# Front part of a graph-network kernel: order of key compares, partial sums, one table load, one GpSimd subtraction, and the height of two bias products

## What was changed

In the tile loop, the compares of a batch are issued one batch before its units are multiplied. In the inner layer the 24 units from batch 24 to batch 29 are spread over the ten steps, two or three to a step, where four had stood ahead of the layer and two in each step; the compares there, too, come one batch ahead. ScalarE loads the table for Gelu right after the copy of `mT`. GpSimd's subtraction of matrix i, for the first nine, also waits until the compares of batch 2i+4 are done. The two bias products multiply 128 rows, filled up with zeros, where 33 and 34 rows were used.

```diff
+        H1_FROM = SETS * (HOT_FOLD + 2)
+        H1_UNITS = [range(H1_FROM + (SETS * HOT_G - H1_FROM) * i // (2 * NC), H1_FROM + (SETS * HOT_G - H1_FROM) * (i + 1) // (2 * NC)) for i in range(2 * NC)]
+        H1_HOT = {i: b for b in range(HOT_H1, HOT_G + 1) for i in range(2 * NC) if (SETS * (b - 1) - 1) in H1_UNITS[i - 1] or (b == HOT_H1 and i == 0)}
...
# GpSimd
-            pool.memset(sel[0:34, :], 0.0).then_inc(S("sel"), 1)
+            pool.memset(sel, 0.0).then_inc(S("sel"), 1)
...
                 pool.wait_ge(S("w_hi"), i + 1)
+                if i + 1 < NKV:
+                    pool.wait_ge(S("hot"), 2 * i + 5)
                 pool.tensor_tensor(lo, raw, hi, ALU.subtract).then_inc(S("w_lo"), 1)
...
# VectorE
             for i in range(2 * NC):
                 c, f = divmod(i, 2)
-                if f == 0:
-                    hot(HOT_H1 + c)
+                if i in H1_HOT:
+                    hot(H1_HOT[i])
...
             for t in range(NT):
-                if t % 2 == 0:
-                    hot(HOT_G + t // 2)
+                if t % 2 == 0 and HOT_G + t // 2 + 1 < NHOT:
+                    hot(HOT_G + t // 2 + 1)
                 g_out(v, 0, t, t % 4)
...
# ScalarE
             a.activation(mT, ps[:, 2:4, 0:D + 1], ACT.Copy).then_inc(S("mT_in"), 1)
+            a.preload_act_table(ACT.Gelu)
             counts(HOT_FOLD)
...
             a.wait_ge(S("w_lo"), NSPLIT)
-            counts(HOT_FOLD + 2)
             a.wait_ge(S("m1_lo"), 1)
...
-                counts(HOT_H1 + c, 2 * f, 2 * f + 2)
+                for u in H1_UNITS[i]:
+                    count(u)
...
# TensorE
-                    ins = pe.matmul(ps[:, bank, :], sel[0:33, :], brow[0:33, :], start=False, stop=True)
+                    ins = pe.matmul(ps[:, bank, :], sel, brow, start=False, stop=True)
...
             sums(HOT_FOLD + 1)
-            sums(HOT_FOLD + 2)
...
-                sums(HOT_H1 + c, 2 * f, 2 * f + 2)
+                for u in H1_UNITS[i]:
+                    unit(u)
...
-                pe.matmul(bank[:, D:2 * D], sel[0:34, :], bout16[0:34, :], start=False, stop=True).then_inc(S("g"), 1)
+                pe.matmul(bank[:, D:2 * D], sel, bout16, start=False, stop=True).then_inc(S("g"), 1)
```

More of the change, by code:

```diff
@@ L400, in _ @@
         def _(pool):
-            pool.memset(bkv[0:33, :], 0.0)
-            pool.memset(bout[0:34, :], 0.0).then_inc(S("bias0"), 1)
+            pool.memset(bkv, 0.0)
+            pool.memset(bout, 0.0).then_inc(S("bias0"), 1)
             pool.memset(ident, 0.0)
@@ L537, in _ @@
             v.wait_ge(S("bkv_in"), 2 * 16)
-            step(v.tensor_reduce(bsum[0:33], bkv[0:33].rearrange("p (s c) -> p s c", c=HC), AX_X, ALU.add))
-            v.scalar_tensor_tensor(bias_kv[0:33].rearrange("p (s c) -> p s c", c=HC), bsum[0:33].rearrange("p (s o) -> p s o", o=1).to_broadcast([33, 16, HC]),
-                                   -1.0 / HC, bkv[0:33].rearrange("p (s c) -> p s c", c=HC), ALU.mult, ALU.add).then_inc(S("bias"), 1)
+            step(v.tensor_reduce(bsum, bkv.rearrange("p (s c) -> p s c", c=HC), AX_X, ALU.add))
+            v.scalar_tensor_tensor(bias_kv.rearrange("p (s c) -> p s c", c=HC), bsum.rearrange("p (s o) -> p s o", o=1).to_broadcast([P, 16, HC]),
+                                   -1.0 / HC, bkv.rearrange("p (s c) -> p s c", c=HC), ALU.mult, ALU.add).then_inc(S("bias"), 1)
             v.wait_ge(S("consts"), 1)
@@ L985, in _ @@
             a.wait_ge(S("bias"), 1)
-            a.activation(brow[0:33, :], bias_kv[0:33, :], ACT.Copy, scale=WS).then_inc(S("bias_hi"), 1)
+            a.activation(brow, bias_kv, ACT.Copy, scale=WS).then_inc(S("bias_hi"), 1)
             a.wait_ge(S("bias_in"), 16 * BIAS_DMAS)
-            a.activation(bout16[0:34, :], bout[0:34, :], ACT.Copy, scale=WS).then_inc(S("bias_hi"), 1)
+            a.activation(bout16, bout, ACT.Copy, scale=WS).then_inc(S("bias_hi"), 1)
             a.wait_ge(S("consts"), 1)
```

## The program it belongs to

```python
xn = _layernorm(x)                               # 2500 x 256
x = x + gnn(xn, edges) + mix(xn[None])[0]        # 42500 edges
x = x + ffn(_layernorm(x)[None])[0]              # 8 experts, top 2

# gnn, three layers:
#   m = concat([h[dst], h[src] - h[dst]]) @ W + b ; segment mean over dst ; relu ; at the end cat @ Wf + bf
# mix:
qkv = (x @ w_qkv + b_qkv)                        # 8 heads of 32
k, v = _ln(k), _ln(v)
kv = einsum('bhnd,bhne->bhde', k, v) / HW
ret = einsum('bhnd,bhde->bhne', q, kv) + bias
return gelu(ret @ w1 + b1) @ w2 + b2 + bias
```

## The kernel as it stood

| | |
|---|---|
| median of 3 runs | 950.85 us (945.95 to 950.92) |
| the profiled execution's own time | 948.91 us |
| its span in the trace | 947.2 us |
| TensorE busy | 814.1 us, 86% of the span |
| VectorE busy | 549.0 us, 58% |
| ScalarE busy | 389.0 us, 41% |
| GpSimd busy | 192.2 us, 20% |
| mean granted TensorE clock | 0.93 |

### One profiled run, no edit

One profiled execution on the slowest core, in us unless ns is written; L12 is line 12 of the kernel. 1 busy time (PEld: TensorE's weight loads), 2 busy tenths in 40 slices (PEclk: granted clock), 3 DMA queues, 4 the chain that ended last, 5 costly groups with the idle time before them and its releaser, 6 DMA issues.

```text
span 947.2 us, 19389 instructions
## 1 busy us (share of the span) xinstructions
PE 814.1 (86%) x6517; PEld 536.3 (57%) x6518; DVE 549.0 (58%) x1002; ACT 389.0 (41%) x888; POOL 192.2 (20%) x182
## 2 busy tenths in 40 slices
PE   0589966798989999999999999582599999999991
PEld 0455553454434444444444445482499999999980
DVE  7889984555192233112341136778577777777760
ACT  1568866433011112111221124291266666666660
POOL 4401110000001100000001011100234444444441
PEclk9899978999999999999999999855699999999996
DMA  9100000000000000000001233781122332232224
GB/s 288 27 1 1 2 1 1 1 1 2 1 1 0 1 0 1 0 0 0 1 0 45 89 133 115 265 292 42 31 35 44 48 51 44 44 51 49 44 37 124
DMA packets 32268, 45.27 MB, mean 48 GB/s; under 512 B 3284, under 2 KB 28164, under 8 KB 32036
## 3 DMA queue, kind: packets, MB, share of 16 engines
q1 hardware_dynamic: 22936, 32.45, 10.0%
q0 software_dynamic: 8768, 12.20, 7.7%
q10 hardware_dynamic: 524, 0.10, 0.1%
HBM read 33.59 MB, written 13.70 MB: 50 GB/s over the span
## 4 chain that ended last, share of the span: by engine, by line
PE 76%; DVE 12%; ACT 6%; issue 2%; DMA 1%; SPq 1%; POOL 0%; POOLq 0%; DVEq 0%; ACTq 0%
PE ps L1429 27%; PE ps L1223 13%; PE ps L1224 13%; PE ps L1225 13%; DVE mem L633 2%; PE ps L1260 2%; PE ps L1479 2%; DVE mem L635 1%; PE ps L1296 1%; PE ps L1297 1%; PE ps L1502 1%; ACT mem L1049 1%; PE ps L1473 1%; DMA mem<-L_mix_b_qkv 1%; DVE mem L577 1%
## 5 line engine op out<-in xcount | busy, mean ns | idle before, releaser
L1223 PE MATMUL ps<-mem 128*128 128x128 f16 (+3 forms) x1376 | 330.7, 266 | 10.6 <-DVE mem L751 3.9
L1224 PE MATMUL ps<-mem 128*128 128x128 f16 (+3 forms) x1376 | 332.6, 266 | 0.0
L1225 PE MATMUL ps<-mem 128*128 128x128 f16 (+3 forms) x1376 | 332.1, 266 | 0.0
L1429 PE MATMUL ps<-mem 128*128 (+2 forms) x1200 | 257.6, 376 | 2.7 <-issue 2.7
L1429 PEld LDWEIGHTS ps<-mem 128*128 128x128 f16 x1200 | 118.0, 98 | 140.0 <-issue 6.1
L1223 PEld LDWEIGHTS ps<-mem 128*128 128x128 f16 (+1 forms) x1376 | 135.2, 98 | 42.9 <-issue 8.3
L1225 PEld LDWEIGHTS ps<-mem 128*128 128x128 f16 (+1 forms) x1376 | 135.5, 99 | 33.6 <-issue 3.0
L1224 PEld LDWEIGHTS ps<-mem 128*128 128x128 f16 (+1 forms) x1376 | 135.2, 98 | 29.5 <-issue 1.4
L1197 ACT ACTIVATE mem<-ps,mem 128x128 f32<-128x128 f32 x352 | 101.2, 382 | 85.6 <-PE ps L1225 85.6
L766 DVE TENSOR_TENSOR mem<-ps,mem 128x512 f32 (+2 forms) x30 | 19.0, 674 | 189.4 <-PE ps L1429 188.8
L467 POOL TENSOR_TENSOR mem<-mem 128x512 f32<-128x512 f32 (+1 forms) x30 | 38.1, 1288 | 414.2 <-ACT mem L1137 285.9
(11 more groups left out here) (267 smaller groups left out, 830.6 us busy)
## 6 DMA issues: line engine op xcount, KB each, us to landing
mem<-L_ffn_W SPq DMA_DIRECT2D x16, 1024.0 KB, 7.6
ysum<-mem SPq DMA_DIRECT2D x5, 512.0 KB, 9.2
xrows<-mem SPq DMA_DIRECT2D x5, 512.0 KB, 7.2
out<-ysum SPq DMA_DIRECT2D x4, 625.0 KB, 6.8
mem<-x SPq DMA_DIRECT2D x2, 768.0 KB, 5.7
mem<-L_gnn_W SPq DMA_DIRECT2D x3, 512.0 KB, 8.1
mem<-L_gnn_Wf SPq DMA_DIRECT2D x4, 256.0 KB, 7.7
mem<-L_ffn_b SPq DMA_DIRECT2D x1, 1024.0 KB, 4.3
```

The lines of the kernel that those rows point to most:

```text
L1223: pe.matmul(out_, w_hi, x_hi, start=first, stop=False)
L1224: pe.matmul(out_, w_hi, x_lo, start=False, stop=False)
L1225: return pe.matmul(out_, w_lo, x_hi, start=False, stop=last)
L1429: ins = pe.matmul(ps[:, bass.ds(2 * (c % 2) + f, 1), 0:n], g_[:, s_, f * P:(f + 1) * P], at[:, bass.ds(c * NT + s_, 1), 0:n], start=s_ == ...
```

## Timing with the edit

Run time went down by 2.6%.

The kernel takes 923.85 us (median of 4 runs, 922.32 to 930.11) where the kernel before takes 948.4 us (median of 4): a ratio of 0.974, with a 95% interval of 0.9708 to 0.9773, or 24.55 us less. Forecast were 931 us, and a range of 923 to 941.

What follows compares the result with a forecast made beforehand. TensorE was taken to wait for VectorE's compares in tile loop and inner layer, VectorE to be busy nearly throughout keys and values. Savings of 6 + 4 + 1.5 + 4 + 4 = 19.5 us gave 931 us, range 923 to 941.

Steps and rivals of the forecast that it cites:

- The tile loop: Tile loop: TensorE's waits for VectorE's compares, about 0.6 us for each of ten pairs of tiles, should go; 6 us.
- The bias product's price: Tile loop: bias product over 34 rows costs TensorE's weight load 0.2 us per tile, 4.2 in all; 128 rows save 4 us.
- The inner layer: Inner layer: of the other 10 us of compare waits, 4 us gained, since ScalarE follows close behind and third units wait.
- The batch ahead of the layer and the table load: Ahead of the inner layer: the batch standing there and the earlier Gelu table load together save 1.5 us.
- Keys and values: Keys and values: VectorE busy nearly throughout; subtraction beside the normalising saves 0.6 us in about eight rounds, taken as 4 us.

## Afterwards

### Why the prediction was right in direction and size, and where a step failed

The change saved 24.55 us (ratio 0.974, interval 0.9708 to 0.9773), where 19.5 us were forecast; 923.85 us lie barely inside the range of 923 to 941. The main cause is that TensorE no longer waits for VectorE's key compares: from the folding to the end of the tile loop these waits were 16.1 us, and 0.8 us are left. With the tile loop's compares put back to their own batch, and all else as changed, the kernel took 935.17 us instead of 923.85; with the inner layer's order put back alone it took 933.46. The third part that counts is the height of the bias products: with 33 and 34 rows put back alone, 930.86 us. The earlier table load and GpSimd's wait are worth nothing that was measured: 924.07 and 924.19 us without them.

By the traces, the tile loop and its end gave 11.4 us (10 forecast), the inner layer 6.4 (4), the batch ahead of it with the table load 1.65 (1.5), keys and values 2.5 (4), and the part behind the loop 2.0 (none). That the batch ahead with the table load comes so close to its forecast is luck, and what keys and values gave came another way than forecast, as told below.

**The tile loop: right.** The forecast took 6 us for the compares' waits and 4 us for the bias products. A pair of tiles went from 5.77 to 4.70 us, which is 10.7 us over ten pairs, and the loop's end, where the last compares no longer stand ahead of the last units, gave some 1.7 us more that had not been counted; 1.1 us was lost between the last Gelu and the first tile. The two parts need one another. Full height without early compares brings a pair to 5.66 us only, early compares without full height to twice 2.57, or 5.14, both together to 4.70. While TensorE waits for compares anyway, a shorter product mostly lengthens the wait: full height took 0.11 us off a pair with late compares and 0.44 with early ones. Over ten pairs that is 3.3 us counted twice, and the single losses of the three parts (11.3, 9.6 and 7.0 us) add up to 27.9, or 3.35 more than the whole gain.

**The bias product's price: right.** The forecast read 4.2 us of issue in the weight loads of 20 products. Each product over few rows starts 0.1 us late, and so does what follows it, while its own duration is the same (0.28 us, and 0.27 with 128 rows). Those 0.2 us a tile are the 4 us forecast.

**The inner layer: mechanism right, and the clock left out.** Of the compares' waits there, 4 us were taken as gain, because ScalarE follows close behind and a third unit in a step must wait for the first one's copy. Both showed: the steps (Gelu to Gelu) now come 1.89 us apart, and 3.38 after a step with three units. But from the first Gelu to the last the time fell by 6.4 us. TensorE's granted clock was not in the sum: it was 0.89 from 147 to 178 us before, and is 1.00 in the layer after the change. In the kernel before, two of the steps that waited for compares took 3.92 and 3.91 us, where the clock was 1.00, and two took 5.24 and 5.40, where it had fallen towards the lower level of 1.2 GHz:

```profile
150.00:155.00 5.00, 2.78 (x20) 1.27 (x19) 3.17 (x4) 3.39 (x8) 0.00 (x0) 1.00 0.02 3
160.00:165.00 5.00, 4.26 (x20) 1.81 (x18) 1.23 (x2) 2.94 (x7) 0.00 (x0) 0.71 0.00 0
```

By these rows the clock's share is some 2.8 us and the order's 3.6, close to the 4 forecast; this is an estimate, since no run changes the one without the other. The old order and the lower clock go together: with that order put back alone the clock in the layer was 0.88, with 8.3 us of waits for compares, while in all six traces with the new order it was 1.00.

**The batch ahead of the layer and the table load: the sum came out by luck.** They were put at 1.5 us together, and from the masked matrix to the first Gelu the time fell by 1.65 us, from 15.74 to 14.09. But this stretch depends on the clock that a run happens to have there. In the trace of the changed kernel, the eight products of the fold ran at the lower level, in 3.72 us; before, in 1.96 at 1.00. In another trace with the same order of work here, they too ran at 1.00, and the stretch took 12.24 us, 3.5 less than before; in the rest it took up to 15.86. The table load has little part in it. Loaded early, it stands ahead of ScalarE's copies of the counts and delays the start of the fold by 0.66 us, of the 1.28 that it saves later; without it the stretch took 14.25 us.

**Keys and values: the step that failed.** The forecast said that VectorE is busy nearly throughout and so is the bound, with TensorE and ScalarE close behind, and that GpSimd's subtraction, placed beside the normalising, would no longer stretch a compare and save 0.6 us in each of about eight rounds, 4 us in all. Both halves are wrong. (A round is one pass over the keys and values of two tiles, from one normalising to the next.) First, nothing was placed: the subtraction starts when ScalarE has delivered its matrix, and the batch that the new wait names was done before: at 70.7 us in the second round, with the subtraction starting at 71.75. In the changed kernel the subtraction still stretches the same compare to 1.74 us, and without the wait it does so in the same place. Second, VectorE was not what held the round. Held back by one more batch, the subtraction did leave the compare, which fell to 1.22 us, and the round stayed at 7.04 us, with VectorE now idle 0.31 us in each; by the chain of waits, TensorE and ScalarE need as long. What took the round from 7.25 to 7.04 us was the bias product: with few rows put back alone it was 7.25 again. This stage gave 2.5 us, less than the 4 forecast, of which 1.5 lie in the rounds and are the bias products'; the rest, ahead of the first round and behind the last, no run separates. The busy share misled: 60.65 of 63 us say that VectorE has little slack, not that someone waits for it. The chain of waits of the kernel before went, in the rounds, through TensorE and ScalarE, and that was the row to read:

```profile
79.09 0.63 ACT mem L1044
...
80.19 0.56 PE ps L1260 x8
```

Only with the bias products shortened did the chain pass to VectorE, and there the two stand level: VectorE's work fills 7.04 us, and taking some of it away gains nothing.

**Not in the sum.** Behind the tile loop the span became 2.0 us shorter. The first 80 neighbour products took 17.43 us instead of 19.11, with a granted clock of 1.00 instead of 0.91. TensorE had stood idle ahead of them for 2.67 us before, and for 1.06 after. With the tile loop's compares put back alone it stood 3.17 us, and the products took 20.21 us at 0.87; in the five other runs it stood at most 1.06 us, and they took 17.43. So this gain goes with the early compares of the tile loop, in two traces against six.

### What to carry to other kernels

Where one engine prepares an operand for another in batches, look at who waits at the first use of a batch: with two buffers, the preparation can be issued a batch ahead, and here that was worth more than all else. Measure two savings on the same loop together: the one that shortens the engine that waits shows its worth only once the wait is gone. And an engine that is 96% busy is not yet the bound; before moving work off it, find a wait that it ends, and see which chain stands right behind. Where the clock differs between two traces, compare stretches of equal clock before crediting a change.

### What the hardware showed

- A product over 33 or 34 rows among products over 128 costs TensorE two gaps of 0.1 us, one ahead of it and one behind it, at the same duration: with 34 rows and 256 columns the starts are 0.21 us apart on either side, with 128 rows 0.11.
- GpSimd's subtraction, whose operands lie in SBUF, stretches VectorE's compare of two SBUF operands from 1.21 to 1.81 us. It left the reduction at 1.21 us when put beside it, and the normalising, which reads PSUM and SBUF, at 1.35. The Trainium skill, "SBUF — State Buffer", section "Who interferes with whom", states this: a VectorE instruction with two SBUF inputs contends with GpSimd's reads, and `tensor_reduce` does not. These traces agree. The stretch is nearly the whole overlap: in the round shown of before, the two run together from 80.23 to 80.96 us, 0.73 us, and the compare takes 0.60 us longer.
- The granted clock differs between runs in a stretch where the kernels do the same: from the first to the second normalising, the changed kernel took 8.37 us, and the same kernel with the tile loop's compares late 9.64. In the windows from 53 to 64 us the clock was 0.84 in the changed kernel and 0.69 in the other, whose one difference acts over 100 us later. The fold's eight products took 1.96 us in one trace and 3.46 to 3.76 in four others, with the same order of work. A difference of one or two microseconds in one trace need not come from the change.
